# Output projection's first loads issued in attention's last head, and attention's stabilisers made by three tensor_reduce instructions

### What is the reference?

```python
def _L1_attn_ref(x, ...):                       # b, s, d = 2, 2048, 256
    h = layernorm(x) * ln_scale + ln_bias
    c_q, c_kv = h @ w_down_q.T, h @ w_down_kv.T
    q, k, v = heads(c_q @ w_up_q.T), heads(c_kv @ w_up_k.T), heads(c_kv @ w_up_v.T)
    q, k = rope(q), rope(k)
    scores = einsum('bhqd,bhkd->bhqk', q, k) / 8
    attn = softmax(scores)
    out = einsum('bhqk,bhkd->bhqd', attn, v).transpose(0, 2, 1, 3).reshape(b, s, H * DH)
    return out @ w_out.T + residual

x = x + _L1_attn_ref(layernorm(x), ...)
x = x + _L1_ffn_ref(layernorm(x), ...)          # 64 experts, top 8
```

### Which lines change?

The stabilisers: the maximum and its negated, rounded copy now lie side by side in `nm`, and `ml` is the negated sum of the two. So the subtraction, a tensor_tensor, has become a tensor_reduce with ALU.add over two elements. The rows that reach `q2` have the other sign, and the rows of `k2` that they meet hold 1.0 instead of -1.0. The first reduce no longer waits for the previous `nm_ready`, but for `row`.

The first loads: `oT0`, `rows0` and `pick` are allocated ahead of attention, and the DMAs of chunk 0 and of the selector are issued ahead of attention's last head; ScalarE's copy into `pick` runs at attention's end. `low` now lies in a part of `wup`, which is free in attention. In the output projection, spreading chunk 0 waits for nothing, the output tiles wait for `w_out` and the router, and these two head the DMA queue. Lines that only follow from the split of `oT` and `rows` into one buffer a chunk are left out.

```diff
+            moe1 = keep.enter_context(ExitStack())
...
+                early = lambda name, shape, dt: moe1.enter_context(nc.sbuf_tensor(name, shape, dt))
+                self.oT0 = early("oT0", [P, H // 2, QB], F32)
+                self.rows0 = early("rows0", [2 * H, QB], F32R)
+                self.pick = early("pick", [2 * H, H // 2, P], F32R)
                 self.softmax_attention()
-            with ExitStack() as moe1:
...
+            self.WR = 18
...
+            self.output_projection()
+            self.expert_pairs()
...
+            low = self.wup[:, 2].rearrange("p (i n) -> p i n", i=2).bitcast(F32R)
...
-            mg = sb("mg", [P, NQB])
-            mh = sb("mh", [P, NQB, NQB], F32R)
+            nm = sb("nm", [P, NQB, 2, NQB])
             ml = sb("ml", [P, NQB, NQB], F32R)
...
-                    for r, src in ((MROW, mh), (MROW + 1, ml)):
-                        sp.dma_start(q2[hh][r:r + 1, at].bitcast(F32), src[:, qb].bitcast(F32)).then_inc(s[f"row{qb}"], 16)
+                    for r, src in ((MROW, nm[:, qb, 1]), (MROW + 1, ml[:, qb].bitcast(F32))):
+                        sp.dma_start(q2[hh][r:r + 1, at].bitcast(F32), src).then_inc(s[f"row{qb}"], 16)
...
                 head(PAIRS - 1, 0, False, False)
+                sp.wait_ge(s["rden"], 32)
+                sp.dma_start(self.oT0[:], self.o_dram[0:H // 2, :, 0:QB].rearrange("g p l -> p g l")).then_inc(s["next_in"], 16)
+                for part in range(2):
+                    sp.dma_start(self.rows0[part * H:(part + 1) * H].bitcast(F32), self.rden[part, 0:H, 0:QB]).then_inc(s["next_in"], 16)
+                sp.dma_start(raw[0][0:2 * H, 0:H // 2 * P].bitcast(F32), self.ins["sel"]).then_inc(s["pick_in"], 16)
                 head(PAIRS - 1, 1, False, True)
                 low_rows(HEADS * NQB - 1)
                 store_o(PAIRS - 1, 1, NQB - 1)
                 for ob in range(2):
                     sp.wait_ge(s[f"o{ob}_out"], 32 + 32 * HEADS * NQB // 2)
-                sp.wait_ge(s["rden"], 32)
+                sp.wait_ge(s["next_in"], 48)
...
-                    link(pool.memset(k2[i][MROW:MROW + 2, :].bitcast(F32), -1.0))
+                    link(pool.memset(k2[i][MROW:MROW + 2, :].bitcast(F32), 1.0))
...
                     qb = j // PER
                     dve.wait_ge(s["u_max"], base * SLOTS + (j + 1))
                     every = mx[:, qb % 2].rearrange("p (t k) -> p t k", k=4)
-                    if base * NQB + qb > 0:
-                        dve.wait_ge(s["nm_ready"], base * NQB + qb)
-                    dve.tensor_reduce(mg[:], every, X, ALU.max).then_inc(s["mg_ready"], 1)
                     if base > 0:
                         dve.wait_ge(s[f"row{qb}"], base * 32)
-                    dve.tensor_reduce(mh[:, qb], every, X, ALU.max).then_inc(s["mg_ready"], 1)
+                    dve.tensor_reduce(nm[:, qb, 0], every, X, ALU.max).then_inc(s["mg_ready"], 1)
+                    dve.tensor_reduce(nm[:, qb, 1].bitcast(F32R), every, X, ALU.max, negate=True).then_inc(s["mg_ready"], 1)
                     dve.wait_ge(s["mg_ready"], 2 * (base * NQB + (qb + 1)))
-                    dve.tensor_tensor(ml[:, qb], mg[:], mh[:, qb].bitcast(F32), ALU.subtract).then_inc(s["nm_ready"], 1)
+                    with nc.allow_low_precision(reason="a difference of two, of which the rest fits the format"):
+                        dve.tensor_reduce(ml[:, qb], nm[:, qb].rearrange("p a t -> p t a"), X, ALU.add, negate=True)\
+                            .then_inc(s["nm_ready"], 1)
...
                 output(HEADS - 1, NQB - 1)
+                act.wait_ge(s["pick_in"], 16)
+                act.activation(self.pick[:], raw[0][0:2 * H, 0:H // 2 * P].bitcast(F32).rearrange("k (g m) -> k g m", g=H // 2),
+                               ACT.Copy).then_inc(s["pick_out"], 1)
...
-            self_in = sb("sel_in", [4 * G, G, P])
-            pick = sb("pick", [4 * G, G, P], F32R)
+            pick = self.pick
             dn = sb("dn", [P, H * L // P])
             rd = sb("rd", [P, H * L // P])
             rh = sb("rh", [P, H * L // P], F32R)
             rl = sb("rl", [P, H * L // P], F32R)
-            oT = sb("oT", [P, OB, G, CH])
-            rows = sb("rows", [4 * G, OB, CH], F32R)
+            oT = [self.oT0] + [sb(f"oT{i}", [P, G, CH]) for i in range(1, OB)]
+            rows = [self.rows0] + [sb(f"rows{i}", [4 * G, CH], F32R) for i in range(1, OB)]
...
-                sp.dma_start(self_in[:], ins["sel"].rearrange("k (g m) -> k g m", g=G)).then_inc(s["weights"], 16)
-                load(0)
                 sp.dma_start(wo[:], ins["w_outT"].rearrange("(g p) n -> p g n", p=P)).then_inc(s["weights"], 16)
                 sp.dma_start(wg[:], ins["router1"].rearrange("(c p) n -> p c n", p=P)).then_inc(s["weights"], 16)
...
-                    dve.wait_ge(s[f"o{c % OB}"], 16 * (c // OB + 1))
+                    if c > 0:
+                        dve.wait_ge(s[f"o{c % OB}"], 16 * (c // OB + (c % OB > 0)))
                     dve.wait_ge(s["r_ready"], c * G + g + 1)
-                    dve.tensor_tensor(oT[:, c % OB, g], oT[:, c % OB, g], ps_r[:, g % 2], ALU.mult).then_inc(s["norm_ready"], 1)
+                    dve.tensor_tensor(oT[c % OB][:, g], oT[c % OB][:, g], ps_r[:, g % 2], ALU.mult).then_inc(s["norm_ready"], 1)
...
-                act.wait_ge(s["weights"], 48)
-                act.activation(pick[:], self_in[:], ACT.Copy).then_inc(s["pick_ready"], 1)
...
-                pe.wait_ge(s["weights"], 48)
-                pe.wait_ge(s["pick_ready"], 1)
-
                 def spread(c, g):
 
                     if c >= NC:
                         return
                     if g == 0:
-                        pe.wait_ge(s[f"r{c % OB}"], 32 * (c // OB + 1))
+                        if c > 0:
+                            pe.wait_ge(s[f"r{c % OB}"], 32 * (c // OB + (c % OB > 0)))
                     if c > 0 or g > 1:
                         pe.wait_ge(s["norm_ready"], c * G + g - 1)
-                    pe.matmul(ps_r[:, g % 2], pick[:, g], rows[:, c % OB], start=True, stop=True).then_inc(s["r_ready"], 1)
+                    pe.matmul(ps_r[:, g % 2], pick[:, g], rows[c % OB][:], start=True, stop=True).then_inc(s["r_ready"], 1)
...
                 for g in range(G):
                     spread(0, g)
+                pe.wait_ge(s["weights"], 32)
```

More of the change, by code:

```diff
@@ L181, in build @@
                 self.release()
+                early = lambda name, shape, dt: moe1.enter_context(nc.sbuf_tensor(name, shape, dt))
+                self.oT0 = early("oT0", [P, H // 2, QB], F32)
+                self.rows0 = early("rows0", [2 * H, QB], F32R)
+                self.pick = early("pick", [2 * H, H // 2, P], F32R)
                 self.softmax_attention()
-            with ExitStack() as moe1:
[L184 to L190, removed]
+            self.WR = 18
+            self.sid = moe1.enter_context(nc.sbuf_tensor("sid", [P, E1 // 2], U32))
+            self.sid_up = moe1.enter_context(nc.sbuf_tensor("sid_up", [CAP, E1 // 2], U32))
+            self.wgu1 = moe1.enter_context(nc.sbuf_tensor("wgu1", [P, self.WR, DC, 2 * F1], F32))
+            self.wd1 = moe1.enter_context(nc.sbuf_tensor("wd1", [F1 // 2, self.WR, 2, D], F32))
+            self.output_projection()
+            self.expert_pairs()
             self.release()
@@ L1432, in softmax_attention @@
             cut = sb("cut", [P, 2, QB], U32)
-            low = sb("low", [P, 2, QB], F32R)
+            low = self.wup[:, 2].rearrange("p (i n) -> p i n", i=2).bitcast(F32R)
             vf = sb("vf", [P, 2, KC, DH])
@@ L1459, in softmax_attention @@
                      "row0 row1 row2 row3 s_full p_ready pf_ready pl_ready vh_ready v_split pv_done scaled sums vl0_ready vx_ready fold_done o_added o0_low o1_low "
-                     "o_ready o0_out o1_out den recip rden").split()
+                     "next_in pick_in pick_out o_ready o0_out o1_out den recip rden").split()
             s = {n: sem(n) for n in names}
@@ L1969, in output_projection @@
             ps_v = ps("ps_v", [P, CH])
-            names = ("turns weights den recip low_ready rden pick_ready r_ready norm_ready o0 o1 o2 r0 r1 r2 x0 x1 out_ready added "
+            names = ("turns weights den recip low_ready rden r_ready norm_ready o0 o1 o2 r0 r1 r2 x0 x1 out_ready added "
                      "x0_out x1_out stat mv_ready std_ready own ln_ready xn_ready xn0_out xn1_out t_ready xT_ready l_ready "
@@ L1981, in load @@
                     b, at = c * CH // L, slice(c * CH % L, c * CH % L + CH)
-                    sp.dma_start(oT[:, c % OB], self.o_dram[b * G:(b + 1) * G, :, at].rearrange("g p l -> p g l"))\
+                    sp.dma_start(oT[c % OB][:], self.o_dram[b * G:(b + 1) * G, :, at].rearrange("g p l -> p g l"))\
                         .then_inc(s[f"o{c % OB}"], 16)
                     for part in range(2):
-                        sp.dma_start(rows[part * 2 * G:(part + 1) * 2 * G, c % OB].bitcast(F32),
```

(3 more changed lines are left out.)

### Where does the old version spend its time?

How to read it: one execution, slowest core, us unless ns; L and a number is a source line. 1 busy time by engine, 2 the same in 40 slices (tenths; PEclk the granted TensorE clock), 3 DMA queues, 4 the chain that set the end, 5 groups by cost and what they waited for, 6 DMA issues and landing times. The chain is left out here.

```text
span 4189.6 us, 55316 instructions
## 1 busy us (share of the span) xinstructions
PE 3758.9 (90%) x17018; PEld 2903.6 (69%) x17018; DVE 3392.4 (81%) x4389; ACT 2623.1 (63%) x3395; POOL 3042.9 (73%) x2832
## 2 busy tenths in 40 slices
PE   7949977869999999999999999999999999979563
PEld 4635545548888888888888888888888888857321
DVE  6845548869999999999999999999999999946511
ACT  6723333337777777777777777777777777733221
POOL 2456765758888888888888888888888888820155
PEclk9969998979999999999999999999999999989676
DMA  7123437852224332242322423224232242046295
GB/s 271 47 65 60 67 78 244 274 160 63 61 58 89 65 65 60 57 92 62 66 59 59 93 60 67 60 57 91 62 66 59 63 88 61 20 160 221 73 248 111
DMA packets 332634, 396.27 MB, mean 95 GB/s; under 512 B 142541, under 2 KB 251922, under 8 KB 319284
## 3 DMA queue, kind: packets, MB, share of 16 engines
q1 hardware_dynamic: 307702, 362.22, 33.9%
q0 software_dynamic: 24640, 30.52, 4.2%
HBM read 232.47 MB, written 117.79 MB: 84 GB/s over the span
## 5 line engine op out<-in xcount | busy, mean ns | idle before, releaser
L1815 ACT ACTIVATE at_ph<-at_ps_s 128x1024 fp32r<-128x1024 f32 x1024 | 1052.7, 1028 | 637.0 <-PE at_ps_s L1864 621.3
L1724 DVE TENSOR_REDUCE at_mx<-at_ps_u 128x2 f32<-128x1024 f32 x1016 | 1239.8, 1220 | 157.5 <-PE at_ps_u L1847 122.1
L1744 DVE TENSOR_TENSOR at_pl<-at_ps_s,at_ph 128x1024 fp32r<-128x1024 f32 x1024 | 1245.8, 1217 | 18.5 <-ACT at_ps_s L1818 17.4
L1818 ACT ACTIVATE at_ps_s<-at_ps_s 128x1024 f32<-128x1024 f32 x1024 | 1032.2, 1008 | 32.6
L1653 POOL TENSOR_TENSOR at_part<-at_ph,at_vl 128x512 f32<-128x512 f32 x768 | 799.0, 1040 | 114.2 <-ACT at_ph L1815 90.2
L1661 POOL TENSOR_TENSOR at_acc<-at_acc,at_part 128x512 f32<-128x512 f32 x640 | 833.5, 1302 | 50.1
L1879 PE MATMUL at_ps_v<-at_ph,at_va 128*128 128x512 f32 x2048 | 812.2, 397 | 1.1 <-DVE at_pl L1744 1.1
L1880 PE MATMUL at_ps_v<-at_pl,at_va 128*128 128x512 f32 x2048 | 812.9, 397 | 0.0
L1882 PE MATMUL at_ps_v<-at_ph,at_vx 128*128 128x512 f32 x1152 | 456.2, 396 | 0.0
L1880 PEld LDWEIGHTS at_ps_v<-at_pl,at_va 128*128 128x128 f32 x2048 | 387.4, 189 | 90.4
L1863 PE MATMUL at_ps_s<-q,k 128*128 128x512 f32 x1024 | 410.9, 401 | 21.6 <-DVE at_pl L1744 19.5
(11 more groups left out here) (285 smaller groups left out, 5446.3 us busy)
## 6 DMA issues: line engine op xcount, KB each, us to landing
wgu<-Wgu_in SPq DMA_DIRECT2D x64, 384.0 KB, 5.1
qT<-pj_rot SPq DMA_DIRECT2D x32, 512.0 KB, 5.2
vT<-pj_vo SPq DMA_DIRECT2D x16, 1024.0 KB, 5.7
kT<-pj_rot SPq DMA_DIRECT2D x32, 512.0 KB, 3.2
k<-kT SPq DMA_DIRECT2D x32, 512.0 KB, 11.6
q<-qT SPq DMA_DIRECT2D x32, 512.0 KB, 9.5
at_q<-at_low SPq DMA_DIRECT2D x128, 128.0 KB, 2.3
at_vf<-vT SPq DMA_DIRECT2D x32, 512.0 KB, 8.7
```

What stands on the lines that cost most here:

```text
L1724: dve.tensor_reduce(mx[:, qb % 2, 2 * i:2 * i + 2], maxima_at(base, j)[:, 0:2], X, ALU.max).then_inc(s["u_max"], 1)
L1744: dve.tensor_tensor(pl[:, n % NP], ps_s[:, n % 2], ph[:, n % NP].bitcast(F32), ALU.subtract)\
L1815: act.activation(ph[:, n % NP], ps_s[:, n % 2], ACT.Exp, scale=DH ** -0.5)\
L1818: act.activation(ps_s[:, n % 2], ps_s[:, n % 2], ACT.Exp, scale=DH ** -0.5)\
```

### What were the times without the change?

| | before |
|---|---|
| time, median of 3 (lowest to highest) | 4191.51 us (4188.62 to 4193.09) |
| profiled execution, its own time | 4191.36 us |
| its span | 4189.6 us |
| busy shares: TensorE, VectorE, ScalarE, GpSimd | 90%, 81%, 63%, 73% |
| attention, 1200 to 3500 us: TensorE matmuls | 9508 |
| attention, 1200 to 3500 us: VectorE busy | 2166.03 us |
| attention, 1200 to 3500 us: GpSimd busy | 1974.64 us |
| attention, 1200 to 3500 us: granted TensorE clock | 1.00 |
| hand-over, 3700 to 3730 us: TensorE busy | 6.82 us |
| hand-over, 3700 to 3730 us: share of the DMA engines, rate | 0.79, 262 GB/s |

### Faster or slower?

New time over old: 0.9822, so faster.

| | before | changed |
|---|---|---|
| time, median of 4 (lowest to highest) | 4191.06 us (4188.62 to 4193.09) | 4116.22 us (4114.55 to 4120.7) |
| span of the profiled execution | 4189.6 us | 4114.6 us |
| ratio, 95% interval | 1 | 0.9822 (0.981 to 0.9835) |

A forecast was written before the change was run, and what follows sets the result against it. Attention was taken to be bound by TensorE and VectorE running nearly without a break, TensorE waiting for VectorE. 57 (stabilisers) + 13 (hand-over) - 1 (early load) = 69 us gave 4122 us, 8 times in 10 between 4097 and 4153.

The forecast's parts named there:

- What bounds attention: Attention, about 900 to 3700 us: TensorE held up some 85 us in 2300, 0.8 us per eight-slot block, waiting for VectorE.
- The main cause: Stabilisers' third instruction, 0.676 us in the mean, waits for GpSimd's addition; as tensor_reduce, about 0.5 us less, 127 times, 65 us.
- How much of the wait comes back: Attention's blocks: slack absorbs delays under some 0.4 us, so 0.45 us a block returns, 57 us.
- The hand-over: From attention to output projection: inputs already in place, output tiles start 14 us sooner, of which 13 count.
- The early 2 MB: Attention's last head: the early load may hold back small transfers behind it, once, 1 us lost.
- The rival: Attention: VectorE's mask instruction `cut` shifts against GpSimd, costing 0.7 us in each of 128 blocks: 4210 us; slower: 0.03.

### Why was the prediction right, with one term mis-sized?

**What bounds attention.** It said that TensorE lost 0.8 us a block of eight slots, waiting for VectorE's subtraction. That TensorE waited for it is confirmed: with VectorE relieved, a block of attention became 0.50 us shorter (64.3 us over 128 blocks), and the weight loads' waits for that subtraction fell from 70.4 to 12.6 us between 1200 and 3500 us. The 0.8 us was an estimate: what the stretch's matmuls, at 0.233 us from start to start, leave of its 2300 us. By the same estimate the changed kernel's 9732 matmuls leave 32 us, or 0.3 us a block. VectorE's idle time in attention hardly moved (183 us before, 180 changed), while its busy time fell from 2622.6 to 2561.9 us: attention became shorter by about what VectorE no longer had to do.

**The main cause.** It said that the tiny subtraction that ended each block's stabilisers waited for GpSimd, and that a tensor_reduce would not. That is the cause of the outcome. The subtraction of 128x4 elements took 0.69 us in the mean of its 128 times and 0.16 us at its least; as a tensor_reduce it takes 0.16 every time. The 95 long ones all started inside a GpSimd instruction and ended 0.015 to 0.022 us behind it. With the new stabilisers alone the kernel took 4124.4 us, 65.3 less than before, and with the early loads alone 4176.7, 13.0 less. With everything changed but this one instruction turned back into one with two inputs in SBUF, it went to 0.73 us in the mean, and attention took 61.6 us longer; so the wait that the change also dropped is not the cause. A tensor_tensor of the same kernel with one input in PSUM started inside a GpSimd instruction 874 times and never took more than 1.226 us, with a median of 1.214. Three more one-input instructions a block ran at 0.159 us each beside GpSimd. The Trainium skill, page "SBUF — State Buffer", section "Who interferes with whom", states the rule: a VectorE instruction with two SBUF inputs contends with a GpSimd instruction that reads SBUF, and on trn2 a `tensor_reduce` never does. The traces here agree on both: the same 128x4 result took 0.161 to 1.274 us from two inputs in SBUF, and 0.160 to 0.166 us by tensor_reduce.

**How much of the wait comes back.** It took 0.45 us a block, 57 us, because a usual slot's slack of 0.4 us would absorb short delays. This is the mis-sized term: attention gave 64.3 us in the changed kernel and 65.4 with the stabilisers alone, out of 67.6 us that the instruction itself lost (88.3 to 20.7 us busy). Going the other way, 72.4 us more in the instruction cost 61.6 us. So between 85% and 97% of such a delay reached TensorE. The slack of 0.4 us is that of the usual slots, and the delay falls in another: in the kernel before, the next scores started 0.055 us behind the end of the subtraction in the median of the 128 stabiliser's slots, against 0.48 to 0.95 us at the seven other places of a block. In the changed kernel the stabiliser's slot has 0.18 us. That alone would leave some 0.12 us a block unused; how the blocks still became 0.50 us shorter was not separated, and stays open.

**The hand-over.** It said 14 us until the output tiles, of which 13 would count. Measured: 29.1 to 14.9 us from attention's last fold to the first output tile, and 13.0 us of the whole with the early loads alone. From the first spread to the first tile it took 6.9 us. The router's weights landed at 3648.1 us, behind those of `w_out`, and the normalisations ended at 3648.8; so the normalisations set the start of the tiles, as it said, with 0.7 us to spare. Unforeseen: the second chunk is spread 2.2 us later after the first tile than before. Of this 0.9 us is the wait for its reciprocal rows; 1.2 us is TensorE's, whose first 16 matmuls of the output tiles took 6.47 us at a mean granted clock of 0.56, against 5.24 us at 0.70.

**The early 2 MB.** It allowed 1 us for small transfers behind them. No loss can be seen: with the early loads alone attention took 2805.3 us, against 2806.0.

**The rival.** It named a shift of VectorE's mask instruction against GpSimd as the way to a slower end. In the changed kernel that instruction took 0.728 us in the mean against 0.717, no shift. With three more small instructions a block the shift did happen: 1.009 us, 36.0 us in all. So the risk was real. What brings the shift about was not tested: with the third instruction read from two inputs in SBUF, 0.57 us longer in each block, the mask instruction stayed at 0.727 us.

The sum of 57 + 13 - 1 = 69 us stood against 74.8 measured; attention gave 7.3 us more than its 57, which the slack had been expected to take, and the rest of the kernel 1.5 us less than its 12.

### What carries over to other kernels?

Where VectorE is the engine that the others wait for and GpSimd is busy, look at the duration of the smallest VectorE instructions, not at their element count: a spread from 0.16 to 1.1 us for four elements is a wait hidden in busy time. If such an instruction reads two operands in SBUF, put the two side by side and make it a tensor_reduce over them, with one of them negated on the way in. The first loads of a stage whose inputs are long ready belong ahead of the barrier, but count what the next chunk then waits for.

### What did the runs show of the hardware?

With a delay of about 0.2 us in each block, from three more one-input instructions, the mean of the mask instruction (tensor_scalar on 128x512 in SBUF) went from 0.728 to 1.009 us. The Trainium skill, page "SBUF — State Buffer", section "Who interferes with whom", says of a VectorE instruction in a mode that uses two ports, which a `tensor_scalar` can be in, that it contends with GpSimd: whoever issues first has the shared pair for the whole instruction, and the other blocks. In the kernel with three more instructions `cut` started 0.17 us into a GpSimd addition and took 1.40 us (2423.91 against 2423.74 to 2425.03), while in the kernel with the two-input instruction a `cut` that started first, at 2073.59, took 0.42 us and GpSimd's addition, begun at 2073.61, took 1.55 instead of 1.30: the trace agrees in both orders.

The issue of the router's weights occupied the DMA queue's issuer for 3.30 us in the kernel before, where 2 MB of `o`, the reciprocal rows and `w_out` had been issued in the 2.1 us ahead of it, and for 0.57 us in the changed kernel, where only `w_out` had. The 2 MB alone did not do it: the reciprocal rows right behind them, at 3708.1 us, took 0.57 us to issue in the kernel before.
